# Attention with adapters on one core: the first three batches' scores as FP32 products in 32-row tiles

### Which function is being tuned?

```python
# B = 16 batches, S = 256 tokens, D = 128, H = 8 heads, dk = 16
def reference(x, Wq, bq, Wk, bk, Wv, bv, gamma, beta, W, b, ids, weights):
    xn = layernorm(x)                                   # no scale, no shift
    # attention, on its own layer norm of xn
    h = layernorm(xn) * gamma + beta
    q = heads(h @ Wq + bq)                              # (B, H, S, 16)
    k = heads(h @ Wk + bk)
    v = heads(h @ Wv + bv)                              # (B, H, S, 128)
    p = softmax(q @ k.T / sqrt(16))
    att = (p @ v).reshape(S, B, D, H).sum(-1).reshape(B, S, D)
    # adapters: 8 of 32 matrices, chosen by ids
    ffn = einsum('k,kod,bsd->bso', weights, W[ids], xn) + einsum('k,ko->o', weights, b[ids])
    return x + att + ffn
```

### Which lines change?

For the first three batches (`FIRST = 3`) the queries and keys are not split and do not pass through DRAM. The columns of the weights are ordered so that a group of 32 partitions holds two heads of 16 rows. From the projection two copies of queries and of keys are made, each with the rows of one of the two heads masked to zero; in the keys the masked rows hold ones, and the negative maxima, transposed by a full 128x128 transpose, are added to the masked rows of the queries. Scores are then FP32 products of 32 rows, four heads in four row groups. At the start four PSUM banks hold scores (`score_bank`); the score lead is 6 heads and grows to 14 within the third batch and the one after. The other thirteen batches keep the stack and its path, shifted by three in their buffer indices. For tokens 8 tiles and up the reciprocal roots come from a bit shift on VectorE and three Newton steps on GpSimd (ScalarE's square root and VectorE's steps stay for the first 8 tiles). The loads, the adapters' mixing, the splits, the statistics and the transposes of the first batches have a new order.

```diff
+FIRST = 3
+EARLY_Z = 2
+LEAD_FIRST, LEAD_SCORES = 6, 14
+        first_q, first_k = sb("first_q", [P, FIRST, 2, S]), sb("first_k", [P, FIRST, 2, S])
+        first_nmax = sb("first_nmax", [P, FIRST, 2, TT, P])
+        def count_ahead(m):
+            if m < H * (FIRST - 1) - 1:
+                return m // 2 * 2 + 2 + LEAD_FIRST
+            return min(H * FIRST + 2 * (m + 1 - H * (FIRST - 1)), m + 1 + LEAD_SCORES, B * H)
+        def score_bank(q):
+            return exp_ps[q - 2] if q in (2, 3) else max_ps[q % 2]
-        STATS = [(0, TT), (TT, 3 * TT), (3 * TT, 8 * TT), (8 * TT, NT)]
+        STATS = [(0, TT), (TT, 4 * TT), (4 * TT, 8 * TT), (8 * TT, 12 * TT), (12 * TT, NT)]
...
         def _(pool):
+            def reciprocal_roots(group):
+                lo, hi = STATS[group]
+                v, y, h, t = var_in[:, :, lo:hi], rstd[:, :, lo:hi], minus_half[:, :, lo:hi], step[:, :, lo:hi]
...
+                pool.tensor_scalar(h, v, -0.5, None, ALU.mult)
+                for last in (False, False, True):
+                    link(pool.tensor_tensor(t, y, y, ALU.mult))
+                    link(pool.tensor_tensor(t, t, h, ALU.mult))
+                    link(pool.tensor_scalar(t, t, 1.5, None, ALU.add))
...
+            normalize(2)
+            normalize(3)
+            sum_value_weights()
+            pool.memset(values[:, :, :, :, G:2 * G], 1.0).then_inc(pool_setup, 1)
+            reciprocal_roots(2)
+            normalize(4)
+            output_bias()
+            split(3)
             normalize(5)
...
         def _(act):
+            def first_half_keys(n):
...
+                for a in range(2):
+                    last = nc.scalar.activation(first_k[:, n, a, :], first_k_ps, ACT.Identity,
+                                                bias=bias_first[:, 1, a:a + 1], scale=mask[:, a:a + 1])
+                last.then_inc(first_keys, 1)
...
         def _(dve):
+            def shift(half):
+                n, a = half // 2, half % 2
+                dve.wait_ge(first_nmax_in_psum, half + 1)
+                nc.vector.tensor_tensor(first_q[:, n, a, :], first_q[:, n, a, :], first_nmax_ps, ALU.add)\
+                    .then_inc(shift_ready, 1)
...
         def _(pe):
+            def score(q, t):
...
+                    if q > 3:
+                        pe.wait_ge(max_done, q - 3 if q < 6 else q - 1)
+                if n < FIRST:
+                    a, rows = u // HALF, slice(A * (u % HALF), A * (u % HALF) + A)
+                    queries, keys = first_q[rows, n, a, t * P:(t + 1) * P], first_k[rows, n, a, :]
...
+                last = nc.tensor.matmul(score_bank(q)[:, t, :], queries, keys, start=True, stop=True)
+            def first_heads(m):
+                for half in half_transposed_at(m):
+                    first_maxima(half)
...
+                for t in range(TT):
+                    for q in ahead:
+                        score(q, t)
+                    shifted(m, t)
+                    shifted(m + 1, t)
...
+            first_queries_keys(0)
+            keep_warm(2)
+            for t in range(TT):
+                for q in range(HALF):
+                    score(q, t)
+            transposes(1)
+            first_queries_keys(1)
+            for t in range(TT):
+                for q in range(HALF, LEAD_FIRST):
+                    score(q, t)
+            first_maxima(0)
+            first_heads(0)
+            transposes(2)
+            first_heads(2)
+            first_queries_keys(2)
+            transposes(3)
+            first_heads(4)
+            queries_keys(3)
+            mixing()
+            first_heads(6)
+            values_adapters(0)
```

More of the change, by code:

```diff
@@ L91, in build @@
         ratio = sb("ratio", [P, NT])
+        minus_half, step = sb("minus_half", [P, 2, NT]), sb("step", [P, 2, NT])
         z = sb("z", [P, 4, TT, D])
@@ L212, in read_stack @@
                     return
[L213 to L226, removed]
+                r = n - FIRST
@@ new lines, in read_stack @@
+                s = r % STACKS
+                if r >= STACKS:
+                    sp.wait_ge(exp_scores, (n - STACKS + 1) * H)
+                sp.wait_ge(parts_stored[r % PARTS], 16 * (r // PARTS + 1))
+                row = 0
+                for count in (3, 2, 1):
+                    sp.dma_start(
+                        stack[row:row + count * DK, s, :, :, :].rearrange("r a h s -> r a (h s)"),
+                        scratch[r % SCRATCHES, 3 - count:3 + count, :]
+                        .rearrange("(a r) (k n) -> (r k) a n", a=2, k=DK)).then_inc(stack_loaded[s], 16)
+                    row += count * DK
@@ L242, in store @@
                       .then_inc(stored[n % 2], 16)
[L244 to L255, removed]
+            load_adapters(sp, 0, K)
+            load_tokens(3, 12, 20)
+            load_tokens(4, 20, 32)
+            write_parts(3)
+            read_stack(3)
+            write_parts(4)
+            read_stack(4)
+            store(0)
+            write_parts(5)
+            for i in range(2, B + 1):
+                if i < 4:
+                    for n in READ[i]:
+                        read_stack(n)
                 write_rows(i + 1)
-                read_stack(i + STACKS - 1)
+                if 4 <= i < B:
+                    for n in READ[i]:
+                        read_stack(n)
                 store(i - 1)
+                if i < B:
+                    for n in PROJECTED[i]:
+                        write_parts(n)
             for q in stored:
@@ L355, in _ @@
[L355 to L363, removed]
+            divide(0)
@@ L364, in _ @@
+            add_tokens(1)
+            split(5)
+            normalize(7)
+            for i in range(2, B + 1):
                 divide(i - 1)
-                split(i + LEAD_PROJ)
-                if i == -1:
-                    output_bias()
+                for n in PROJECTED.get(i, ()):
+                    split(n)
                 add_tokens(i)
-                if i > -2:
-                    normalize(i + LEAD_PROJ + 2)
+                if i == 2:
+                    reciprocal_roots(3)
+                    normalize(8)
+                    normalize(9)
+                if i == 4:
+                    reciprocal_roots(4)
+                if i > 2:
+                    normalize(i + 7)
@@ L456, in value_columns, with exponential_and_maxima @@
                     last.then_inc(values_ready, 1)
+            def exponential_and_maxima(i, u):
+                exponential(i, u)
+                for n in batch_transposed_at(i * H + u + 1):
+                    maxima(n)
             roots(0)
+            act.dma_start(mix_all[:, :], weights.rearrange("(a k) -> a k", a=1).to_broadcast([P, K]))\
+               .then_inc(mix_loaded, 16)
+            act.dma_start(ids_col[:, :], ids.rearrange("(k a) -> k a", a=1)).then_inc(ids_loaded, 16)
             tokens(0)
+            act.dma_start(mix_col[:, :], weights.rearrange("(k a) -> k a", a=1)).then_inc(mix_loaded, 16)
@@ L474, in _ @@
[L474 to L498 removed]
+            diagonals(0, 4)
@@ new lines, in _ @@
+            queries_keys(4, 1)
+            value_columns(1)
+            exponential_and_maxima(1, 4)
+            exponential_and_maxima(1, 5)
+            tokens(5)
+            exponential_and_maxima(1, 6)
+            exponential_and_maxima(1, 7)
+            queries_keys(5, 0)
+            queries_keys(5, 1)
+            for i in range(2, B + 1):
+                exponential_and_maxima(i, 0)
+                if i > 2 and i in PROJECTED:
+                    queries_keys(PROJECTED[i][0], 0)
+                exponential_and_maxima(i, 1)
+                if i > 2 and i in PROJECTED:
+                    queries_keys(PROJECTED[i][0], 1)
+                if i == 2:
+                    value_columns(2)
+                exponential_and_maxima(i, 2)
+                exponential_and_maxima(i, 3)
+                if i == 2:
+                    tokens(6)
+                value_columns(i + LEAD_VALUES)
+                exponential_and_maxima(i, 4)
+                if i == 3:
+                    tokens(8)
+                exponential_and_maxima(i, 5)
+                if i == 2:
+                    queries_keys(6, 0)
+                exponential_and_maxima(i, 6)
+                if i == 3:
+                    queries_keys(8, 0)
+                    queries_keys(8, 1)
+                if i == 2:
+                    queries_keys(6, 1)
+                if i == 2:
+                    tokens(7)
+                if i > 2:
+                    tokens(i + 6)
+                exponential_and_maxima(i, 7)
@@ new lines, in masks, with bias_in_order_of_heads @@
+            def masks():
+                dve.wait_ge(ident_ready, 1)
+                rows = ident[:, :].rearrange("p (j a k) -> p a j k", a=2, k=DK)
+                nc.vector.tensor_reduce(mask[:, :], rows, AX.XY, ALU.add)
+                for a in range(2):
```

(162 more changed lines are left out.)

550 lines of the change are left out of this document (290 added, 260 removed).

### Where does the old version spend its time?

How to read it: one execution, slowest core, us unless ns; L and a number is a source line. 1 busy time by engine, 2 the same in 40 slices (tenths; PEclk the granted TensorE clock), 3 DMA queues, 4 the chain that set the end, 5 groups by cost and what they waited for, 6 DMA issues and landing times.

```text
span 180.2 us, 3767 instructions
## 1 busy us (share of the span) xinstructions
PE 151.6 (84%) x1252; PEld 95.1 (53%) x1253; DVE 130.4 (72%) x327; ACT 116.2 (64%) x282; POOL 105.4 (59%) x137
## 2 busy tenths in 40 slices
PE   5139676557988999999999999999999999998770
PEld 1024343343966667666656666666655646654320
DVE  2078985679099796978879697887889889895201
ACT  3004349404099788797979879797957767678650
POOL 2890349998056577979796797976644304134032
PEclk9999969978579999999999999999999999999997
DMA  3890387996910939496685959577596663010100
GB/s 78 225 268 0 104 202 175 251 241 164 217 41 2 204 89 240 110 210 134 166 171 134 224 136 209 131 177 160 139 205 175 123 162 75 5 31 2 33 29 29
DMA packets 28708, 24.63 MB, mean 137 GB/s; under 512 B 3530, under 2 KB 25298, under 8 KB 28690
## 3 DMA queue, kind: packets, MB, share of 16 engines
q1 hardware_dynamic: 24528, 22.68, 54.5%
q10 hardware_dynamic: 4130, 1.71, 3.6%
q0 software_dynamic: 32, 0.00, 0.0%
HBM read 15.87 MB, written 8.39 MB: 135 GB/s over the span
## 4 chain that ended last, share of the span: by engine, by line
POOL 37%; issue 32%; DVE 11%; PE 8%; ACT 6%; ACTq 4%; POOLq 1%
POOL z L298 7%; POOL rest L309 6%; POOL summed L335 6%; POOL result L326 6%; POOL normed L318 6%; POOL parts L311 3%; POOL parts L313 3%; DVE bn L514 2%; PE qk_ps L788 2%; DVE nmax L608 2%; PE out_ps L716 2%; ACT mix_ident L400 1%; ACTq L391 1%; DVE mean_var L517 1%; DVE z L562 1%
## 5 line engine op out<-in xcount | busy, mean ns | idle before, releaser
L608 DVE TENSOR_REDUCE nmax<-max_ps 128x2 f32<-128x512 f32 x128 | 81.9, 674 | 18.2 <-PE max_ps L729 18.0
L419 ACT ACTIVATE probs<-exp_ps 128x512 f32<-128x512 f32 x128 | 72.6, 593 | 20.4 <-PE exp_ps L745 19.8
L729 PE MATMUL max_ps<-stack 96*128 96x256 bf16 x256 | 50.3, 281 | 7.4 <-DVE nmax L608 6.5
L745 PE MATMUL exp_ps<-stack 98*128 98x256 bf16 x256 | 48.7, 273 | 1.8 <-ACT probs L419 1.7
L729 PEld LDWEIGHTS max_ps<-stack 96*128 96x128 bf16 x256 | 20.0, 99 | 32.7 <-issue 13.9
L318 POOL TENSOR_TENSOR normed<-att,rden 128x256 f32<-128x256 f32 x16 | 9.9, 619 | 45.8 <-DVE rden L641 45.8
L760 PE MATMUL out_ps<-probs,values 128*32 128x256 f32 x512 | 34.3, 385 | 0.7 <-ACT probs L419 0.7
L745 PEld LDWEIGHTS exp_ps<-stack 98*128 98x128 bf16 x256 | 24.2, 98 | 8.2 <-ACT probs L419 5.0
L309 POOL TENSOR_TENSOR rest<-qk,parts 128x512 f32<-128x512 f32 x15 | 17.3, 1154 | 12.9 <-ACT parts L438 12.8
L634 DVE STREAM_TRANSPOSE att<-out_ps 128x512 f32<-128x512 f32 x16 | 11.5, 717 | 16.1 <-PE out_ps L760 16.1
L437 ACT ACTIVATE qk<-qk_ps,bias_qk 128x256 f32<-128x256 f32 x32 | 15.3, 478 | 8.7 <-PE qk_ps L788 8.7
(11 more groups left out here) (76 smaller groups left out, 140.4 us busy)
## 6 DMA issues: line engine op xcount, KB each, us to landing
parts_dram<-parts SPq DMA_DIRECT2D x16, 384.0 KB, 4.9
stack<-parts_dram SPq DMA_DIRECT2D x15, 384.0 KB, 4.6
stack<-parts_dram SPq DMA_DIRECT2D x15, 256.0 KB, 5.1
stack<-parts_dram SPq DMA_DIRECT2D x17, 128.0 KB, 5.4
out_dram<-result SPq DMA_DIRECT2D x16, 128.0 KB, 4.9
x_flat<-in_L_attn_x_dram ACTq DMA_DIRECT2D x2, 512.0 KB, 6.7
x_flat<-in_L_attn_x_dram ACTq DMA_DIRECT2D x1, 640.0 KB, 6.2
wsel<-in_L_ffn_W_dram SPq DMA_DIRECT2D x8, 64.0 KB, 4.4
```

The costliest lines, as they stand in the source:

```text
L419: nc.scalar.activation(probs[:, u, :, :], exp_ps[u % 2][:, :, :], ACT.Exp, scale=SCALE)\
L608: nc.vector.tensor_reduce(nmax[:, n % 2, u * TT:(u + 1) * TT], max_ps[u % 2][:, :, :], AX.X, ALU.max, negate=True).then_inc(max_done, 1)
L729: last = nc.tensor.matmul(max_ps[u % 2][:, t, :], stack[0:STACK, s, 0, u, t * P:(t + 1) * P], stack[0:STACK, s, 1, u, :], start=True, stop ...
L745: last = nc.tensor.matmul(exp_ps[u % 2][:, t, :], stack[:, s, 1, u, t * P:(t + 1) * P], stack[:, s, 0, u, :], start=True, stop=True)
```

### What were the times without the change?

| | before |
|---|---|
| median of 3 runs | 181.56 us (181.46 to 183.64) |
| profiled execution | 181.97 us, span 180.2 us |
| PE busy | 151.6 us, 84% |
| DVE busy | 130.4 us, 72% |
| ACT busy | 116.2 us, 64% |
| POOL busy | 105.4 us, 59% |

### What did the forecast say?

The prediction took latency, not an engine, to bound the start. The fourth batch's first exponential moving from about 78 to 57 us gave 21 us less, minus 2 us for handover stalls: 163 us, range 155 to 174.

### Faster or slower?

New time over old: 1.053, so slower.

The changed kernel is slower: 194.27 us (median; 190.93 to 194.66) against 182.16 us before, a ratio of 1.053 with a 95% interval of 1.037 to 1.069. The forecast was 163 us, in a range of 155 to 174.

A forecast was written before the change was run, and what follows sets the result against it.

The forecast's parts named there:

- latency, not an engine, bounds the start: Before the first exponential, at 50 to 54 us: the forecast took waiting, not a busy engine, as the bound.
- the 35 us from 17.7 us to the first exponential: At the start: some 35 us for splitting queries and keys, the DRAM round trip, taking maxima and returning them as rows.
- A pair of heads in 2.6 us: First three batches: 1.35 us of maxima plus about 1.2 us of waiting per pair; twelve pairs are 31 us.
- not at 57 us: Fourth batch's first exponential in the changed kernel: forecast at 57 us, after twelve pairs with statistics and shifts between.
- the 78 us of the forecast: Fourth batch's first exponential in the kernel before: put at about 53 + 25 = 78 us.
- The other thirteen batches keep their pace: After the first three batches: claimed unchanged pace, about 8.3 us for a batch of eight heads.
- The first exponential was forecast for 23 us: At the start: from 17.7 us, maxima, a transpose, an addition and shifted products; first exponential 30 us earlier.
- the 1.07 us that the forecast took for a set: Scores of a head pair: eight FP32 products in 1.07 us if row tiles run side by side as column tiles do.
- The warning of 195 us: First three batches: 32-row tiles run one after another, 5.7 us per pair, end about 195 us; slower by over 2%: 0.07.

### Why was the prediction wrong?

**Main cause.** The head start was real: the first exponential came at 20.7 us instead of 52.9 us. It was spent in the first six batches, which took 86.7 us instead of 47.6 us, because work of the engines that used to lie ahead of the first exponential came to lie among the heads: behind the first exponential TensorE was busy for 26.6 us more and idle for 14.5 us more. Of the 39 us lost, runs showed some 12 us to lie in four costs together: TensorE at half clock, the Newton steps and statistics in line among the heads, the FP32 products, and the round trip of the maxima. With 24 products of zeros in the first 28 us, and the Newton steps and late statistics moved forward, the kernel took 187.9 us. With BF16 products and no round trip of the maxima in the first three batches as well, it took 181.8 us, level with the kernel before (ratio 0.985, 0.977 to 0.994). With one of these four taken away alone it stayed behind, at 189.2 to 192.0 us.

**The step that failed** is the first: that latency, not an engine, bounds the start, and that the 35 us from 17.7 us to the first exponential go into splitting the first batch's queries and keys, taking them through DRAM and returning the maxima. The kernel before shows otherwise. Its chain of waits from 17.7 to 52.9 us holds no transfer at all, but 13.5 us of TensorE, 12.0 us of VectorE and 7.8 us of ScalarE. The statistics of later tiles (L514), the projections of another batch (L788), the mixing of the adapters (L716, at half clock) and a load of ScalarE's table (L496) stand in it:

```profile
19.47 1.95 DVE bn L514 x10
...
38.63 1.71 PE qk_ps L788 x4
...
45.50 3.73 PE out_ps L716 x16
...
51.06 1.28 ACT L496
```

The first batch's transfers through DRAM ran from 19.5 to 27.7 us and those of its maxima from 42.4 to 44.8 us, 10.6 us of the 35 us. TensorE's products for the first exponential began at 51.8 us, 7.0 us after the last rows had landed.

So what the change took from in front of the first exponential was work more than waiting, and most of it only moved. The first 52.9 us of the kernel before held 34.4 us of TensorE (10.4 us of it products of zeros) and 33.3 us of VectorE. In the changed kernel 15.9 us (5.7 us of it products of zeros) and 13.6 us lie ahead of the first exponential. The rest of the work was moved behind it, where TensorE was already busy for 23.86 of 23.86 us in three batches of the kernel before. That the moved work as such makes up what the four costs leave of the loss was argued from these sums, not shown: with the projections of batches 4 to 8 cut to an eighth of their columns the kernel took 194.7 us, no less. Batches 3 to 5 then took 30.7 us instead of 35.7 us, but the first three 56.1 us instead of 51.0 us, at a mean granted clock of 0.81 instead of 0.92.

**A pair of heads in 2.6 us** (1.35 us of maxima and 1.2 us of waiting for the products) was the term of the sum that was missized: twelve pairs took 51.0 us, 4.2 us each. The term held the eight products and the maxima, and left out what stands between two pairs in TensorE's queue: mixing, projections, values and products of other batches, at a mean granted clock of 0.92. The fourth batch began at 71.7 us, not at 57 us. (In the kernel before it began at 76.6 us, not at the 78 us of the forecast.) Of the 27.9 us between the forecast and the profiled execution, the first three batches hold 17.0 us and what follows them 13.2 us; the earlier first exponential gave 2.3 us back.

**The other thirteen batches keep their pace**: eleven did, or nearly, and two did not. Batches 3 and 4 took 27.6 us instead of 15.9 us. TensorE waited 4.6 us for the normalised tokens (`z`) of batch 8 behind Newton steps on GpSimd and 3.1 us for VectorE's late statistics. Moving both forward gave 0.5 per cent, less than the noise; in the run with the Newton steps alone moved a wait of 3.1 us, and with both 3.6 us, for the rows of the maxima stood in their place.

**What held.** The first exponential was forecast for 23 us and came at 20.7 us, in part by luck: the first batch's queries were in SBUF at 11.6 us instead of the 17.7 us that the sum began with, and the way from there took 9.1 us instead of 5.3 us. The 32-row tiles do run side by side. On TensorE's timeline of the changed kernel, a set of eight products (two records each) takes from 32.27 to 33.4 us:

```profile
32.27 0.48 PE L964 MATMUL max_ps<-first_k,first_q 32*128 32x256 f32 x2
32.29 0.48 PE L986 MATMUL exp_ps<-first_q,first_k 32*128 32x256 f32 x2
...
33.02 0.38 PE L964 MATMUL max_ps<-first_k,first_q 32*128 32x256 f32 x2
33.04 0.38 PE L986 MATMUL exp_ps<-first_q,first_k 32*128 32x256 f32 x2
...
60.75 1.13 PE L986 MATMUL exp_ps<-first_q,first_k 32*128 32x256 f32 x8
```

That is the 1.07 us that the forecast took for a set. The warning of 195 us for tiles that run one after another met the time (194.27 us) by accident; its mechanism did not occur. The Trainium skill, in "TensorEngine Tiling (Array Packing)", section "Key Properties", says that different tiles can work in parallel, and the trace agrees. The last line shows the limit: in the third batch the scores ahead already come from the stack, only two row groups are in use, and four products take the same 1.1 us.

**What stays open.** With the four costs gone, six batches still take 80.3 us in a profiled execution of 182.96 us, 33 us more than before. The chain of the changed kernel lies on TensorE for 31.0 of the 51.0 us of its first three batches. Whether the order of TensorE's queue, the moved work or the falling clock holds this rest was not separated: no run had light work and full clock throughout. Nor was the shorter lead of the scores tested, 6 heads ahead of the exponentials instead of 14 in the first batches.

### What carries over to other kernels?

Before a late first result is put down to latency, read the chain of waits that leads to it: engines may stand in it, and transfers not. Before an early start is counted as gain, add up what each engine does ahead of it, and ask where that work goes: an engine that is full in the steady state takes it at its full price. Time a first group by all that stands in the in-order queue between its steps, not by its own steps. When one wait is moved away, look for the one that ended just before it, and take several suspects away at once to see whether they add up.

### What did the runs show of the hardware?

**Less work, lower clock.** From 20 to 72 us the mean granted clock was 0.97 with the products of zeros added by 28 us and the Newton steps and statistics moved forward. With BF16 products and no round trip of the maxima on top it was 0.80, and with the projections cut as well 0.74. The means over the whole span, of all runs of these three kernels, point the same way: 0.95 to 0.97, 0.93 to 0.96 and 0.89 to 0.94. The work is not all of it, though: the changed kernel's own runs had 0.91 to 0.95 over the span, and from 20 to 72 us it had 0.92, but 0.83 with the Newton steps moved and nothing left out. At half clock, the 1.2 GHz of its two levels, sixteen records of attention products take 1.87 us instead of 1.0 us. The Trainium skill, in "TensorE: Matmul & The Clock Gate", section "What's actually happening", puts it so: "the default state is throttled, and activity releases the throttle". The trace agrees: work taken from TensorE went with a lower clock. How much of the time saved was lost again in this way was not measured.

**VectorE held up by GpSimd.** The shift and the multiplication that seed the Newton steps act on 16 columns. At 30 and 68 us, with GpSimd idle, they took 0.17 us each, but at 96 us, with GpSimd at work, 1.13 and 0.65 us. VectorE's timeline of the changed kernel has

```profile
67.97 0.17 DVE L699 TENSOR_SCALAR rstd<-var_in 128x16 int32<-128x16 int32 x1
...
96.19 1.13 DVE L699 TENSOR_SCALAR rstd<-var_in 128x16 int32<-128x16 int32 x1
97.35 0.65 DVE L701 TENSOR_SCALAR rstd<-rstd 128x16 int32<-128x16 int32 x1
```

and GpSimd's at that time

```profile
96.14 1.15 POOL L389 TENSOR_TENSOR parts<-rest,parts 128x512 bf16<-128x512 f32 x1
97.25 0.72 POOL L411 TENSOR_TENSOR summed<-adapters,x_flat 128x256 f32<-128x256 f32 x1
```

Each of VectorE's two ends within 0.05 us of the end of an instruction of GpSimd. The Trainium skill, in "SBUF — State Buffer", section "SBUF: two separate sides", has the two engines share a port pair under an exclusive lock, held for a whole instruction, of which VectorE's instructions take part in some modes or with two inputs from SBUF alone. These rows agree with it; in which mode the two seeds ran, they do not show.
